# Outer products of the last prefix pass summed in a PSUM bank by TensorE, and prefix matrices spread in pieces of one half of the chunks

### What does this kernel compute?

```python
def step(wkv, x):
    d, a, knt, rk, vt, rt = x
    tmp = jnp.einsum('bhj,bhjk->bhk', a * knt, wkv)
    wkv = d[..., None] * wkv - knt[..., None] * tmp[:, :, None, :] + vt[..., None] * rk[:, :, None, :]
    return (wkv, jnp.einsum('bhij,bhj->bhi', wkv, rt))
...
x = x + _L0_attn_a_ref(_layernorm(x, axis=-1), ...)
x = x + _L0_ffn_ref(_layernorm(x, axis=-1), ...)
x = x + _L0_attn_b_ref(_layernorm(x, axis=-1), ...)
x = x + _L0_ffn_ref(_layernorm(x, axis=-1), ...)
```

### Which lines change?

In the last of the three passes `deposit` is replaced by `gather`: TensorE multiplies each outer product by the identity and sums it in a PSUM bank, which first takes what `gathered` holds from the passes before. The matrix is transposed as soon as the last `cut` is done, in an operation apart from the transpose of the sum, which reads the bank. Each `spread` now fills one half of the chunks and four of the eight columns (before: all chunks and two columns), in four products of 128 columns instead of two of 256; the second piece is copied by VectorE instead of ScalarE, and the links of a half wait for the two pieces of that half. The two block operations behind the links share a semaphore. The durations known to the planner, its priorities (a new table, left out here) and the counts of filler products are new, so the order of the work of each engine is too.

```diff
--- before.py
+++ after.py
...
@@ -120,8 +120,8 @@
 
 
 WARM = {"start": (10, None), ("in", 0): (5, None), ("wo",): (6, None), ("in", 1): (1, None), ("in", 2): (3, None), ("in", 3): (2, None),
-        ("mid_T", 0): (14, None), ("mid_T", 1): (25, None), ("gate", 0): (2, None), ("spread", 0): (5, None), ("blocks",): (59, None),
-        ("back",): (57, None), ("back_T",): (10, None), ("o_hid",): (4, None), ("o_out",): (1, None), ("ffn", 4): (8, None),
+        ("mid_T", 0): (11, None), ("mid_T", 1): (27, None), ("route", 0): (1, None), ("spread", 0): (2, None), ("blocks",): (59, None),
+        ("back",): (49, None), ("back_T",): (10, None), ("o_hid",): (4, None), ("o_out",): (3, None), ("ffn", 4): (12, None),
         ("route", 4): (3, None)}
 
 HOP, HOP_TO_POOL = 0.04, 0.082
...
@@ -178,6 +178,7 @@
 
 
 READ = 2
+GATHER = 2
 
 
 def op(engine, kind, args, *after, takes=(), at=0.0):
@@ -351,7 +352,7 @@
 
 def gathered_by(k, n):
 
-    return ("deposit" if k or n else "deposit_mul", k, n)
+    return ("gather" if k >= GATHER else "deposit" if k or n else "deposit_mul", k, n)
 
 
 END_OF_PREFIX = (len(PREFIX) - 1, STEPS - 1)
@@ -370,7 +371,10 @@
         op("dve", "cut_mul", (k, n), ("carry", k, n))
         op("dve", "cut", (k, n), ("cut_mul", k, n), ("value_mul", k, n))
         op("pool", "deposit_mul", (k, n), ("value", k, n), gathered_by(*free) if free else None)
-        if k or n:
+        if k >= GATHER:
+            op("pe", "gather", (k, n), ("deposit_mul", k, n), gathered_by(*earlier_step(k, n, 1)),
+               takes=[(("gathered",), ("turned", 3))] if (k, n) == (GATHER, 0) else [])
+        elif k or n:
             op("pool", "deposit", (k, n), ("deposit_mul", k, n), gathered_by(*earlier_step(k, n, 1)))
 
 
@@ -407,27 +411,33 @@
         if c < NC - 1:
             op("pe", "unfold", (c,), ("hop", c))
         op("act", "hop_copy", (c,), ("hop", c), ("hop", c - 1) if c else None)
-    op("dve", "turned", (2,), ("hop_copy", NC - 2), ("turned", 1))
+
+
+def piece_in(n):
+
+    return ("piece_in",) if n == 1 else ("chain_in", n)
 
 
 def plan_prefix_chain():
 
-    op("dve", "turned", (0,), ("cut",) + END_OF_PREFIX, gathered_by(*END_OF_PREFIX))
+    op("dve", "turned", (0,), ("cut",) + END_OF_PREFIX, ("turned", 1))
+    op("dve", "turned", (3,), gathered_by(*END_OF_PREFIX))
+    op("dve", "turned", (2,), ("hop_copy", NC - 2))
     for n in range(4):
-        op("pe", "spread", (n,), ("turned", 0), ("picks",), takes=[(("spread", n), ("chain_in", n))])
-        op("act", "chain_in", (n,), ("spread", n))
+        op("pe", "spread", (n,), ("turned", 0), ("picks",), takes=[(("spread", n), piece_in(n))])
+        op("dve" if n == 1 else "act", piece_in(n)[0], piece_in(n)[1:], ("spread", n))
     for c in range(HALF):
         for u in (0, 1):
-            op("dve", "link_mul", (u, c), ("chain_in", 3), ("link", u, c - 1) if c else ("chain_start",))
+            op("dve", "link_mul", (u, c), *(() if c else (piece_in(2 * u + 1), ("chain_in", 2 * u), ("turned", 3))), ("link", u, c - 1) if c else ("chain_start",))
             op("dve", "link", (u, c), ("link_mul", u, c))
 
 
 def plan_back():
-    op("dve", "late_blocks", (), ("link", LATE, HALF - 1))
-    op("dve", "blocks", (), ("link", 0, HALF - 1))
-    op("pe", "blocks_T", (), ("blocks",), takes=[(("blocks",), ("blocks_copy",))])
+    op("dve", "blocks", (1,), ("link", LATE, HALF - 1))
+    op("dve", "blocks", (0,), ("link", 0, HALF - 1))
+    op("pe", "blocks_T", (), ("blocks", 0), takes=[(("blocks",), ("blocks_copy",))])
     op("act", "blocks_copy", (), ("blocks_T",))
-    op("pe", "stitch", (), ("blocks_copy",), ("late_blocks",), takes=[(("stitch",), ("stitch_copy",))])
+    op("pe", "stitch", (), ("blocks_copy",), ("blocks", 1), takes=[(("stitch",), ("stitch_copy",))])
     op("act", "stitch_copy", (), ("stitch",))
     op("pe", "onto_own", (), ("stitch_copy",), ("hop_copy", NC - 1), takes=[(("onto_own",), ("joined",))])
     op("dve", "joined", (), ("onto_own",), ("turned", 2))
@@ -868,6 +878,11 @@
         def near(slot):
             return keys_near[:, slot, :].rearrange("p (h i) -> p h i", h=HL)
 
+        def piece(n):
+
+            cs, js = slice(HALF * (n // 2), HALF * (n // 2 + 1)), slice(N // 2 * (n % 2), N // 2 * (n % 2 + 1))
+            return chain[:, cs, :, js].rearrange("p c i j -> p j i c")
+
         def slide(c):
 
             at = c // 2 * N
@@ -1218,8 +1233,7 @@
 
             def chain_in(n):
                 act.wait_ge(*done("spread", n))
-                act.activation(chain[:, :, :, 2 * n:2 * n + 2].rearrange("p c i j -> p j i c"),
-                               bank("spread", n)[:].rearrange("p (j i c) -> p j i c", j=2, i=N), ACT.Copy).then_inc(S["chain_in"], 1)
+                act.activation(piece(n), bank("spread", n)[:].rearrange("p (j i c) -> p j i c", j=N // 2, i=N), ACT.Copy).then_inc(S["chain_in"], 1)
 
             def blocks_copy():
                 act.wait_ge(*done("blocks_T"))
@@ -1451,21 +1465,30 @@
                 for _ in range(IDLE):
                     mm(bank("hops", (c + 1) % 2)[:, 2 * TOK - P:], ident[:], ident[:])
 
+            def gather(k, n):
+
+                pe.wait_ge(*done("deposit_mul", k, n))
+                if (k, n) == (GATHER, 0):
+                    pe.wait_ge(*done(*gathered_by(*earlier_step(k, n, 1))))
+                    mm(take("gathered")[:, 0:TOK], ident[:], gathered[:], stop=False, skip_group_check=True)
+                mm(bank("gathered")[:, 0:TOK], ident[:], outer[:, n % 2], start=False, skip_group_check=True).then_inc(S["gather"], 1)
+
             def spread(n):
 
                 pe.wait_ge(*done("turned", 0))
                 pe.wait_ge(*done("picks"))
                 dst = take("spread", n)
-                mm(dst[:, 0:TOK], pick[:, 2 * n, :], fin_T)
-                mm(dst[:, TOK:2 * TOK], pick[:, 2 * n + 1, :], fin_T).then_inc(S["spread"], 1)
+                for j in range(N // 2):
+                    ins = mm(dst[:, P * j:P * (j + 1)], pick[:, N // 2 * (n % 2) + j, :], fin_T.rearrange("p (i c) -> p i c", c=NC)[:, :, HALF * (n // 2):HALF * (n // 2 + 1)])
+                ins.then_inc(S["spread"], 1)
 
             def turn_blocks():
-                pe.wait_ge(*done("blocks"))
+                pe.wait_ge(*done("blocks", 0))
                 pe.transpose(take("blocks")[:, 0:P], blocks, ident[:]).then_inc(S["blocks_T"], 1)
 
             def stitch():
 
-                pe.wait_ge(*done("late_blocks"))
+                pe.wait_ge(*done("blocks", 1))
                 dst = take("stitch")
                 mm(dst[:, 0:P], late_blocks[:, 1, :], ident[:], stop=False)
                 pe.wait_ge(*done("blocks_copy"))
@@ -1887,15 +1910,19 @@
 
                     dve.wait_ge(*done("read", STEPS // READ - 1))
                     dve.transpose(own_T.rearrange("p w x -> p (w x)"), fin.rearrange("p w x -> p (w x)")).then_inc(S["turned"], 1)
+                elif u == 0:
+                    dve.wait_ge(*done("cut", *END_OF_PREFIX))
+                    dve.transpose(fin_T, onward[:]).then_inc(S["turned"], 1)
                 elif u == 2:
                     dve.wait_ge(*done("hop_copy", NC - 2))
                     dve.transpose(own_lanes.rearrange("p (k m b) -> p k m b", m=HALF, b=2), slides[:, :, 0:HALF * N].rearrange("p b (m k) -> p k m b", k=N)).then_inc(S["turned"], 1)
                 else:
-                    dve.wait_ge(*done("cut", *END_OF_PREFIX))
                     dve.wait_ge(*done(*gathered_by(*END_OF_PREFIX)))
-                    step.inc(dve.transpose(fin_T, onward[:]))
-                    step.wait()
-                    dve.transpose(chain[:, :, :, N].rearrange("p c i -> p i c"), gathered[:].rearrange("p (i k) -> p i k", i=N)).then_inc(S["turned"], 1)
+                    dve.transpose(chain[:, :, :, N].rearrange("p c i -> p i c"), bank("gathered")[:, 0:TOK].rearrange("p (i k) -> p i k", i=N)).then_inc(S["turned"], 1)
+
+            def piece_in_one():
+                dve.wait_ge(*done("spread", 1))
+                dve.tensor_copy(piece(1), bank("spread", 1)[:].rearrange("p (j i c) -> p j i c", j=N // 2, i=N)).then_inc(S["piece_in"], 1)
 
             def chain_start():
 
@@ -1906,8 +1933,9 @@
 
             def link_mul(u, c):
                 if c == 0:
-                    dve.wait_ge(*done("chain_in", 3))
-                    dve.wait_ge(*done("turned", 0))
+                    dve.wait_ge(*done("chain_in", 2 * u))
+                    dve.wait_ge(*done(*piece_in(2 * u + 1)))
+                    dve.wait_ge(*done("turned", 3))
                     dve.wait_ge(*done("chain_start"))
                 else:
                     dve.wait_ge(*done("link", u, c - 1))
...
```

(26 more changed lines are left out.)

### What does the profiler show before the change?

How to read it: one execution, slowest core, us unless ns; L and a number is a source line. 1 busy time by engine, 2 the same in 40 slices (tenths; PEclk the granted TensorE clock), 3 DMA queues, 4 the chain that set the end, 5 groups by cost and what they waited for, 6 DMA issues and landing times. The chain is left out here.

```text
span 344.0 us, 6748 instructions; the slowest of 8 cores (341.0 to 344.0 us)
## 1 busy us (share of the span) xinstructions
PE 326.5 (95%) x2473; PEld 313.5 (91%) x2473; DVE 244.7 (71%) x630; ACT 153.0 (44%) x283; POOL 139.4 (41%) x199
## 2 busy tenths in 40 slices
PE   8898899999999999999999999979989999789996
PEld 8688799999999999999998999869989999589996
DVE  3688867444436999899999998968973978244433
ACT  0961326325579477953277534382114020352220
POOL 3296992000111376665343369976960000100000
PEclk9999899999999999999999999695558999999999
DMA  6995000000000000000000000000000000000000
GB/s 156 320 328 209 3 0 3 3 0 2 0 2 0 2 3 0 3 0 3 0 2 0 3 1 2 0 3 0 1 2 0 0 3 2 0 2 0 2 0 17
DMA packets 3776, 9.24 MB, mean 27 GB/s; under 512 B 672, under 2 KB 1312, under 8 KB 3616
## 3 DMA queue, kind: packets, MB, share of 16 engines
q1 hardware_dynamic: 3456, 8.54, 7.8%
q10 hardware_dynamic: 288, 0.28, 0.3%
HBM read 8.69 MB, written 0.13 MB: 26 GB/s over the span
## 5 line engine op out<-in xcount | busy, mean ns | idle before, releaser
L1258 PE MATMUL bank<-z_hi,w_lo 128*128 128x256 f32 x320 | 99.5, 311 | 0.7 <-DVE h_buf L1679 0.4
L1258 PE MATMUL bank<-z_lo,w_hi 128*128 128x256 f32 x320 | 90.5, 283 | 0.0
L1258 PE MATMUL bank<-z_hi,w_hi 128*128 128x256 f32 x320 | 90.3, 282 | 0.0
L1258 PE MATMUL bank<-w_down,h_buf 128*128 128x128 f32 x640 | 83.6, 275 | 0.0
L1110 ACT ACTIVATE s_buf<-bank 128x512 f32<-128x512 f32 x80 | 47.5, 598 | 81.0 <-PE bank L1258 80.3
L1679 DVE TENSOR_TENSOR h_buf<-s_buf,bank 128x512 f32<-128x512 f32 x80 | 54.6, 682 | 37.7 <-PE bank L1258 31.8
L1258 PEld LDWEIGHTS bank<-w_down,h_buf 128*128 128x128 f32 x640 | 77.7, 191 | 0.0
L1258 PEld LDWEIGHTS bank<-z_hi,w_lo 128*128 128x128 f32 x320 | 61.3, 192 | 1.7 <-issue 0.6
L1258 PEld LDWEIGHTS bank<-z_hi,w_hi 128*128 128x128 f32 x320 | 61.4, 192 | 0.3
L1258 PEld LDWEIGHTS bank<-z_lo,w_hi 128*128 128x128 f32 x320 | 60.8, 190 | 0.0
L1258 PE MATMUL bank<-ident 128*128 128x128 f32 x430 | 55.3, 290 | 1.6 <-POOL early L921 1.6
(11 more groups left out here) (239 smaller groups left out, 520.9 us busy)
## 6 DMA issues: line engine op xcount, KB each, us to landing
ring<-in_gate_up SPq DMA_DIRECT2D x4, 512.0 KB, 8.6
w_down<-in_down SPq DMA_DIRECT2D x8, 256.0 KB, 10.9
pack<-in_pack SPq DMA_DIRECT2D x1, 1164.5 KB, 17.8
lanes<-in_gate_up SPq DMA_DIRECT2D x2, 512.0 KB, 11.8
x<-in_x SPq DMA_DIRECT2D x4, 128.0 KB, 4.8
fields<-in_gate_up SPq DMA_DIRECT2D x1, 512.0 KB, 14.0
work<-in_gate_up SPq DMA_DIRECT2D x1, 512.0 KB, 15.8
keep<-in_mask SPq DMA_DIRECT2D x1, 384.0 KB, 18.0
```

What stands on the lines that cost most here:

```text
L1258: return pe.matmul(dst, lhs, rhs, start=start, stop=stop, **kw)
```

### How fast was the old version?

| | |
|---|---|
| median of 3 runs | 345.84 us (344.93 to 346.11) |
| profiled execution, its own time | 346.05 us |
| its span on the slowest core | 344.0 us (cores 341.0 to 344.0) |
| TensorE busy, share of the span | 326.5 us, 95% |
| VectorE busy | 244.7 us, 71% |
| ScalarE busy | 153.0 us, 44% |
| GpSimd busy | 139.4 us, 41% |
| mean granted clock of TensorE | 0.940 to 0.950 by core |

### What happened to the run time?

The edit cost 1.5% of the run time.

| | before | after |
|---|---|---|
| median of 4 runs | 345.79 us | 351.01 us |
| range | 344.93 to 346.11 | 350.43 to 351.49, and one disturbed execution at 365.82 |
| after to before | | 1.0153 (95% interval 1.0113 to 1.0193) |
| span of the slowest core in the profiled execution | 344.0 us | 348.7 us (its own time 350.54) |
| cores of that execution | 341.0 to 344.0 us | 346.3, 347.3, 348.7 us on three; 337.8 to 338.0 us on five |

The account below looks back on a forecast made before the run. The prediction saw one serial tail as the bound: last prefix pass, hand-over, 32 links on VectorE, read-out. Gains of 1.1, 0.6 and 0.5 us gave 345.84 - 2.2 = 343.6, put at 343.5 us, range 341.0 to 346.3.

Parts of the forecast that it names:

- The stretched hops cost nothing, as their result is wanted late.: TensorE, last pass: eight identity products stretch the hops by up to 6 us; counted as nothing, result wanted before the join.
- strongest other way: TensorE's order: stretched hops ahead of the spreads delay these from 256.33 to near 259.5; 347.5 us; slower overall given 0.10.
- the rival: Same as strongest other way: spreads held behind the stretched hops, time 347.5 us; slower overall given 0.10.
- The clock was taken as given.: TensorE, last pass: identity products priced at a granted clock of 0.50, each perhaps 0.7 to 0.9 us.
- Both transposes leave the path: 1.1 us.: Hand-over from last prefix pass to spreads: waits for the last GpSimd sum and second transpose vanish, gaining 1.1 us.
- 0.6 us from pieces by half.: First spread to links: early half starts some 2 us sooner, late half about as now; only 0.6 us gain counted.
- 0.5 us behind the links: Early half's blocks to the join, 2.7 us: turn and its copy hide behind late links, gaining 0.5 us.
- The new order may give or take 1 us.: Elsewhere in the kernel: the changed order of work may shift the time by 1 us either way.

### Why was the prediction wrong?

**The main cause.** The change puts nine products of 256 columns with the identity (eight sums, and one that loads the old sum) between the hops in TensorE's queue, eight of the nine ahead of the spreads. The hops are the chain of products for the core's own tokens, the spreads the four groups of products that lay out the prefix matrix for the links. Wherever the granted clock stayed at 0.50 through the last prefix pass, each identity product held the queue for 0.85 us or more, TensorE had no idle time left (16.00 of 16 us on core 1, the slowest), and the spreads, which stand behind all hops, started at 259.88 us, 4.9 us after the matrix they read was ready. Shown from three sides: with GpSimd summing again and every other part of the change kept, the kernel took 344.21 us instead of 351.01, at the same low clock; with the products kept and fillers that brought the clock back to 1.00 on all cores, it took 340.07 us, and 339.94 on another chip with the fillers placed so that nothing was left out; and with GpSimd's sums but fillers among the hops, the cores that stayed at 0.50 again needed 22.0 to 23.6 us from the first step of the pass to the first spread, as the changed kernel's slow cores did (23.7), where 17.2 are enough at that clock without either.

**"The stretched hops cost nothing, as their result is wanted late."** This is the step that failed. The prediction sized the products rightly (0.7 to 0.9 us each, up to 6 us in all; measured 0.85 us each, and 6.9 us for the eight ahead of the spreads). It then looked at who needs the hops' result, the last product before the join, and booked no cost. But what matters is also who stands behind the hops in TensorE's order, and all four spreads do: on core 1 they started only when the last hop and two fillers were through. The prediction named just this as its strongest other way, with spreads near 259.5 us and a time of 347.5 us. The spreads came at 258.5 to 259.9 us on the slow cores. The time came 3.5 us above that estimate, largely because behind the spreads the kernel lost 1.2 us where 0.6 and 0.5 us of gain had been counted.

The trace of before already had little room: TensorE busy 15.33 of 16 us at 0.50 in the last pass, and from the end of the last hop at 253.0 us to the spreads at 256.33 us 3.3 us, most of it fillers. Timeline of the kernel before, core 3, TensorE, the last hop's products and the fillers (two records each):

```profile
251.97 1.18 PE L1258 MATMUL bank<-fold_rows,slides 128*128 128x8 f32 x4
253.00 2.48 PE L1258 MATMUL bank<-ident 128*128 128x128 f32 x10
```

Work of 6.9 us doesn't fit into 3.3, which should have made the rival the forecast. The new order had used up that room besides: it puts twelve hops instead of eleven behind the first step of the pass, 1.3 us at 0.50, and with GpSimd summing again the last hop and two fillers end just as the spreads start (251.29 us on core 1). From the first step to the first spread the changed kernel's slow cores took 5.5 us more than before, which comes out of these parts to within 0.1 us: 6.6 for the products, 1.3 for the hop and 1.0 for the two fillers, less the 3.3 of room.

**The clock was taken as given.** The prediction reckoned with one clock for all cores. The products themselves change it: on five of eight cores it was back at 1.00 by about 240 us, soon after the first of them (237.19 on core 3), where without them it was 0.50 on all eight from 235 to 250 us. Those five cores ended at 338 us, 6 us ahead of the slowest one of before. On three it stayed at 0.50 and they ended at 346 to 349 us. The metric takes the slowest, so the good cores are worth nothing. What tips a core to one side or the other these runs don't settle: cores 1 and 3 ran the same products, with the pass begun 1.9 us apart. The three slow cores did begin it last (234.7 to 236.2 us, the others 233.9 to 234.2), but with GpSimd's sums and fillers through the pass the slow cores (230.7 to 233.1) began before and behind the quick ones (231.5 to 232.5). The Trainium skill, TensorE: Matmul & The Clock Gate, Part 1, states that the monitor that gates the clock watches recent activity on a free-running schedule, so that the same kernel comes out differently from run to run. The runs agree: over the six executions of the changed kernel on record, two to seven of the eight cores came out slow.

**"Both transposes leave the path: 1.1 us."** Right. From the end of the last cut to the first spread it was 1.58 us before (254.75 to 256.33) and 0.53 us on the quick core 3 (250.36 to 250.89). On the slow cores the gain is buried under the queue.

**"0.6 us from pieces by half."** Nothing at the low clock: from the first spread to the first link (the first product of the prefix chain on VectorE) 6.93 us before and 6.92 us after on core 1. The early half's links did not start sooner: the last sum stands behind the spreads in TensorE's queue, and its transpose (265.82) and that of the own lanes (266.32) stand ahead of the first link on VectorE (266.80). With GpSimd summing again they did start sooner, 5.6 us behind the first spread on the core whose clock stayed at 0.50 longest, but the late half then waited for its pieces, and from the first spread to the join it took 21.0 us, against 20.9 before. On core 3, at the full clock, the first link comes 5.29 us behind the first spread; how much of that is the clock and how much the pieces was not measured apart.

**"0.5 us behind the links", the early half's turn hidden behind late links.** Wrong sign. The planner still alternated the two halves link by link and put the late half's blocks ahead of the early half's, so nothing was hidden: first link to join took 14.01 us before and 14.37 us after on core 1, 14.36 on core 3.

**"The new order may give or take 1 us."** Too small: the last pass began at 235.2 to 238.1 us before and at 233.9 to 236.2 us after, 2.0 us earlier on the slowest core of each. Once the products are gone 1.8 us remain as a gain (344.21 us, beside 346.02 for the kernel before). In that kernel's profiled execution the slowest core's span is 1.0 us shorter than before: the pass begins 0.7 us earlier, the first spread comes 1.0 us sooner behind it (the own tokens' transpose no longer stands in the pass, and the sum's no longer ahead of the spreads), and the rest is 0.7 us longer. Behind the join the changed kernel lost 0.8 us (66.7 us before, 67.5 after on core 1, to the end of the span), where the clock in the window from 290 to 300 us is 0.83 instead of 1.00. The loss goes with that dip: core 5, whose clock was 1.00 in that window, took 66.7 us. Whether the fewer fillers of the new table brought the dip was not tested.

### What carries over to other kernels?

Work put on an engine that "has slack" must be priced against what stands behind it in that engine's queue, not only against who reads its result; if, as here, the engine has three microseconds to spare ahead of a critical instruction, seven microseconds of work cost at least some four. Price it at the lowest clock that any core shows in that stretch, since the slowest core sets the time. And where a stretch tips between two clocks, look at all cores: a profile of one good core (338 us) would have called this change a success, and one filler per hop ahead of the stretch, with five at its start, made it one on all eight.

### What did the runs show of the hardware?

- One program in one execution gave two kinds of cores, 337.8 to 338.0 us and 346.3 to 348.7 us, apart by whether TensorE's granted clock rose from 0.50 (1.2 GHz) back to 1.00 (2.4 GHz) around 240 us. This did not follow the dies.
- Busy time does not tell the two kinds apart: from 240 to 256 us TensorE showed 16.00 of 16 us busy on core 1 at a granted 0.50 (65 records of products) and 15.12 of 16 us on core 3 at 1.00 (116 records).
- With one filler of 128 columns behind each of 18 hops (five behind one) the clock was 1.00 from 210 to 230 us on all cores, in both kernels that had them ahead of the last pass and at its start alone, where the changed kernel had 0.50 to 1.00. The same fillers carried on through the last pass in place of the products of 256 columns did not keep it there: four of eight cores stayed at 0.50 through the pass, and each filler there delayed the hops by some 0.42 us (1.73 us from hop to hop instead of 1.31).
- At 0.50 a hop with its two small products repeats every 1.31 us, at 1.00 every 0.87 us; an f32 product of 256 columns holds the queue 0.85 and 0.43 us.
